# Rotor phases as outer products on TensorE, with casts, one partial sum and the output gate rearranged

**Profiler page.** How to read it: one execution, slowest core, us unless ns; L and a number is a source line. 1 busy time by engine, 2 the same in 40 slices (tenths; PEclk the granted TensorE clock), 3 DMA queues, 4 the chain that set the end, 5 groups by cost and what they waited for, 6 DMA issues and landing times.

```text
span 71.9 us, 1153 instructions; the slowest of 8 cores (70.7 to 71.9 us)
## 1 busy us (share of the span) xinstructions
PE 60.6 (84%) x305; PEld 45.1 (63%) x305; DVE 60.8 (85%) x143; ACT 58.4 (81%) x148; POOL 58.4 (81%) x66
## 2 busy tenths in 40 slices
PE   3999699479999995999999999997899959789500
PEld 1334366256675792989549868994599939489400
DVE  3089949999999999989999999999989999699350
ACT  3405548939999999999999989999999989999100
POOL 6909649997999999999998799999999989990000
PEclk9999999999999999999999999999999999999997
DMA  0519799981000000000000000000000000000013
GB/s 0 155 36 182 138 270 219 306 266 41 0 5 0 0 14 0 0 0 0 0 0 0 0 0 5 0 0 0 9 0 0 5 0 0 0 0 0 0 36 109
DMA packets 4326, 3.23 MB, mean 45 GB/s; under 512 B 352, under 2 KB 3680, under 8 KB 4320
## 3 DMA queue, kind: packets, MB, share of 16 engines
q1 hardware_dynamic: 4176, 3.15, 16.9%
q10 hardware_dynamic: 144, 0.02, 0.2%
HBM read 2.90 MB, written 0.26 MB: 44 GB/s over the span
## 4 chain that ended last, share of the span: by engine, by line
ACT 29%; PE 25%; DVE 19%; DMA 11%; issue 9%; SPq 1%; DVEq 0%; ACTq 0%
DMA wv_in<-w_v_dram 7%; PE psum L795 7%; ACT w_part L599 6%; PE psum L737 6%; PE psum L781 5%; DMA xt<-x_dram 4%; ACT h_sq L623 4%; DVE assoc L383 3%; PE psum L833 3%; ACT hT L627 3%; DVE turn_r L336 3%; PE psum L773 2%; PE psum L812 2%; ACT outer L592 2%; DVE psum L376 2%
## 5 line engine op out<-in xcount | busy, mean ns | idle before, releaser
L279 POOL TENSOR_TENSOR assoc<-assoc,trig 128x1024 f32<-128x1024 f32 x7 | 16.6, 2376 | 1.0 <-DVE assoc L388 0.9
L267 POOL TENSOR_TENSOR turned<-pos_s,rot 128x512 f32<-128x512 f32 x8 | 10.2, 1278 | 0.3
L599 ACT ACTIVATE w_part<-wo,coef 128x128 f32<-128x128 f32 x32 | 10.2, 422 | 0.0
L383 DVE TENSOR_TENSOR_SCAN assoc<-psum,assoc 128x255 f32<-128x255 f32 x16 | 10.0, 668 | 0.0
L285 POOL TENSOR_TENSOR assoc<-assoc 128x512 f32<-128x512 f32 x7 | 9.0, 1279 | 0.5
L773 PE MATMUL psum<-w_part,y 128*128 128x256 f32 x32 | 8.2, 385 | 0.9 <-POOL y L274 0.9
L781 PEld LDWEIGHTS psum<-wo,assoc 128*128 128x128 f32 x60 | 8.0, 196 | 0.4
L781 PE MATMUL psum<-wo,assoc 128*128 128x128 f32 x60 | 8.2, 280 | 0.0
L730 PE MATMUL psum<-warm_pe 128*128 128x512 bf16 x16 | 6.1, 562 | 1.2 <-DVE warm_pe L442 1.2
L376 DVE SCALAR_TENSOR_TENSOR psum<-psum,par,trig 128x512 f32<-128x512 f32 x8 | 6.0, 756 | 0.8 <-ACT trig L577 0.2
L773 PEld LDWEIGHTS psum<-w_part,y 128*128 128x128 f32 x32 | 5.6, 190 | 1.6 <-POOL y L274 1.1
(11 more groups left out here) (139 smaller groups left out, 171.6 us busy)
## 6 DMA issues: line engine op xcount, KB each, us to landing
wv_in<-w_v_dram SPq DMA_DIRECT2D x2, 256.0 KB, 6.1
wo<-w_o_dram SPq DMA_DIRECT2D x2, 256.0 KB, 7.3
wvt<-w_v_t_dram SPq DMA_DIRECT2D x1, 512.0 KB, 9.4
xt<-x_dram SPq DMA_DIRECT2D x1, 256.0 KB, 2.9
wk_in<-w_k_dram SPq DMA_DIRECT2D x1, 256.0 KB, 9.5
wu_in<-w_up_t_dram SPq DMA_DIRECT2D x1, 256.0 KB, 7.1
wd_in<-w_down_t_dram SPq DMA_DIRECT2D x1, 256.0 KB, 7.2
out_dram<-res SPq DMA_DIRECT2D x2, 128.0 KB, 2.2
```

Source lines behind the costliest of these rows:

```text
L267: nc.gpsimd.tensor_tensor(turned[:, :, :, :], pos_s[:, c % 2, :, :].unsqueeze(2).broadcast_to((P, 2, 2, NL)), chunk_rotors(c).unsqueeze(1) ...
L279: nc.gpsimd.tensor_tensor(rows, rows, trig[:, c % NT, :, :], ALU.mult).then_inc(s_aprobe, 1)
L383: nc.vector.tensor_tensor_scan(row, ps_assoc[:, j, 0:L - 1], row, 0.0, ALU.add, ALU.add).then_inc(s_ascan, 1)
L599: nc.scalar.mul(w_part[:, c, n, :], wo[:, c, :], coef[:, c, n:n + 1]).then_inc(s_wpart, 1)
```

**Timings so far.**

| | before |
|---|---|
| time, median of 3 runs | 74.27 us (73.83 to 80.29) |
| the profiled execution's own time | 73.61 us |
| its span on the slowest core | 71.9 us |
| TensorE busy | 60.6 us (84%) |
| DVE busy | 60.8 us (85%) |
| ACT busy | 58.4 us (81%) |
| POOL busy | 58.4 us (81%) |
| POOL's sums of cosine and sine rows (line 285), 7 of them | 9.0 us, 1279 ns each |
| chain of waits: ACT, TensorE, DVE, DMA | 29%, 25%, 19%, 11% |

**Task.**

```python
# T = 512, DM = 128, H = 16 heads of D = 64: HD = 1024 channels
xn = layernorm(x)
k  = exp(1j * 10 * (xn @ Wk))                  # key phasors
v  = xn @ Wv
rotors = exp(1j * t[:, None, None] * freqs)    # position phasors
pos    = real(cumsum(v * rotors) * conj(rotors)) / sqrt(t + 1)
assoc  = real(cumsum(v * conj(shift(k, 1))) * k) / sqrt(t + 1)
s = (pos * gate[:, 0] + assoc * gate[:, 1]) @ Wo
h = gelu(ternary_linear(xn, w_up))             # weights to -1, 0, 1; rows divided by their rms
g = silu(ternary_linear(h, w_down))
out = x + s * g
```

**Change tried.**

- A second copy of the frequencies comes in as one row of 1024 on one partition, scaled by ACT. TensorE multiplies pieces of it with a row of 128 times (eight products of contraction length 1) into the PSUM banks that DVE filled before. Eight of the 16 warm-up products go before them, four after, four are dropped.
- On ACT, the rounding of rotor groups 2 and 3 and the cast of the last half of `w_k` move ahead of block 0's loop, and the cast of the second half of the position sums comes from DVE to ACT. On DVE the three products for the phases and a copy of the times vanish, and the subtractions move ahead. The load of the last half of `w_k` goes ahead of that of `w_v_t`.
- Block 5 is not summed on POOL: TensorE projects its cosine and sine rows by twice as many products. Block 6 is summed in two halves.
- At the tail, three squares move ahead of the last block's sines, the copy of the parts ahead of the square root, the reciprocal behind the last scan, and POOL gates the even tiles in place of ACT.

```diff
+UNSUMMED = (5,)
...
             def sum_probed(c):
+                if c in UNSUMMED:
+                    return
                 pool.wait_ge(s_aprobe, c + 1)
...
+                for cols in (slice(0, T),) if c < CB - 2 else (slice(0, L), slice(L, T)):
+                    nc.gpsimd.tensor_tensor(rows[:, COS, cols], rows[:, COS, cols], rows[:, SIN, cols], ALU.add).then_inc(s_asummed, 1)
...
+            pool.wait_ge(s_silu, 2)
+            nc.gpsimd.tensor_tensor(parity(gt[:, :, :], EVEN), parity(gt[:, :, :], EVEN), parity(inv_sqrt_t.unsqueeze(2).broadcast_to((P, R, DM)), EVEN), ALU.mult).then_inc(s_gate[EVEN], 1)
...
-            dve.wait_ge(s_tps, 1)
-            rotor_turns(1)
             rotor_r(0)
...
-            rotor_turns(2)
-            coefficients()
+            rotor_r(1)
+            rotor_r(2)
...
-            rotor_turns(3)
-            rotor_r(1)
+            coefficients()
+            rotor_r(3)
...
-                if c == 0:
-                    rotor_r(2)
-                    rotor_r(3)
...
             act.dma_start(par[:, :], params).then_inc(s_par, 16)
+            act.dma_start(freqs[:, :], freq_row).then_inc(s_freqs, 16)
...
+            act.wait_ge(s_freqs, 16)
+            nc.scalar.mul(freqs[:, :], freqs[:, :], 1.0 / TWO_PI).then_inc(s_tfreqs, 1)
             rotor_n(0)
             rotor_n(1)
             rotor_trig(0)
             k_high(0)
+            rotor_n(2)
+            rotor_n(3)
...
             whole(1)
+            act.wait_ge(s_tr_pd, 2)
+            nc.scalar.copy(xpd[0][:, L:T], ps_tiles[1]).then_inc(s_pdhi[1], 1)
             rotor_abs(1)
             rotor_trig(1)
+            k_high(2)
             whole(2)
             key_trig(1)
             outer_scaled(0)
-            k_high(2)
-            rotor_n(2)
-            rotor_n(3)
             for c in range(CB):
+                if c == 5:
+                    for r in range(1, R):
+                        squares(r)
...
                 if c == 6:
                     act.wait_ge(s_trig, through(CB - 1))
                     nc.scalar.copy(ps_probe, trig[:, (CB - 1) % NT, :, 0:L]).then_inc(s_probe, 1)
+                    act.wait_ge(s_parts, CB)
+                    nc.scalar.copy(parts[:, :, :].rearrange("p n m -> p (n m)"), ps_parts).then_inc(s_copied, 1)
                     act.wait_ge(s_hss, R)
...
-                    act.wait_ge(s_parts, CB)
-                    nc.scalar.copy(parts[:, :, :].rearrange("p n m -> p (n m)"), ps_parts).then_inc(s_copied, 1)
...
+            def rotor_turns(g):
+                first, stop = ROTOR_GROUPS[g]
+                blocks = range((first - PH_END) // NL, (stop - PH_END) // NL)
+                for n, c in enumerate(blocks):
+                    last_product = nc.tensor.matmul(ps_turns[g][:, n * NL:(n + 1) * NL], freqs[:, c * P:(c + 1) * P], t_row[:, :], start=True, stop=True)
+                last_product.then_inc(s_rturns, 1)
...
-            warm_up(WARMERS)
+            warm_up(WARMERS - 8)
+            pe.wait_ge(s_trow, 1)
+            pe.wait_ge(s_tfreqs, 1)
+            for g in (1, 2, 3):
+                rotor_turns(g)
+            warm_up(4)
...
             for r in range(R):
                 spread(r)
+            project_parity(CB - 2, EVEN)
             pe.wait_ge(s_last, 1)
             project_assoc(CB - 1, EVEN, last, 2)
-            project_summed(CB - 2)
+            project_parity(CB - 2, ODD)
```

More of the change, by code:

```diff
@@ L94, in of_time, with build @@
     return row.rearrange("p (e l a) -> p e a l", e=2, a=2)[:, r % 2, r // 2, :]
-def build(nc, x, params, w_k, w_v, w_v_t, w_o, w_up_t, w_down_t, out):
+def build(nc, x, params, freq_row, w_k, w_v, w_v_t, w_o, w_up_t, w_down_t, out):
     ctx = ExitStack()
@@ L110, in build @@
         ones, neg_ones = sb("ones", [P, P]), sb("neg_ones", [P, P])
-        t_row = sb("t_row", [P, NL])
+        t_row, freqs = sb("t_row", [1, NL]), sb("freqs", [1, C])
         xt, xn = sb("xt", [P, R, DM]), sb("xn", [P, R, DM])
@@ L171, in build @@
         ps_turns = (ps_pd, ps_share, ps_parts, ps_total)
-        ps_times = ps_v[:, 0:NL]
         ps_out = ps_total.rearrange("p (r m) -> p r m", m=DM)
-        s_x, s_par, s_wvt, s_wu, s_wd = (sem(n) for n in ("x_in", "params_in", "w_v_t_in", "w_up_in", "w_down_in"))
+        s_x, s_par, s_freqs, s_wvt, s_wu, s_wd = (sem(n) for n in ("x_in", "params_in", "freqs_in", "w_v_t_in", "w_up_in", "w_down_in"))
         s_wk, s_wv, s_wo = ([sem(f"{name}_in_{n}") for n in range(count)] for name, count in (("w_k", 3), ("w_v", 2), ("w_o", 2)))
@@ L178, in build @@
         s_stats, s_aggr, s_veps, s_rstd, s_q = (sem(n) for n in ("stats_done", "aggr_done", "var_eps_done", "rstd_done", "q_steps"))
-        s_xn, s_tr_xn, s_tr_pd, s_xhi, s_xlo, s_pdhi, s_pdlo = (sem(n) for n in ("xn_done", "xn_transposed", "xn_sums_transposed", "xnT_hi", "xnT_lo", "xpd_hi", "xpd_lo"))
+        s_xn, s_tr_xn, s_tr_pd, s_xhi, s_xlo, s_pdlo = (sem(n) for n in ("xn_done", "xn_transposed", "xn_sums_transposed", "xnT_hi", "xnT_lo", "xpd_lo"))
+        s_pdhi = [sem(f"xpd_hi_{n}") for n in range(2)]
         s_wkhi, s_wklo, s_wvhi, s_wvlo = (sem(n) for n in ("w_k_hi", "w_k_lo", "w_v_hi", "w_v_lo"))
-        s_tps, s_freq, s_rx, s_rn, s_rr, s_rabs, s_rsin, s_rot, s_coef = (sem(n) for n in ("t_row_in_psum", "freq_turns_done", "rotor_turns", "rotor_n", "rotor_r", "rotor_abs", "rotor_sin", "rotor_done", "coef_done"))
+        s_tfreqs, s_freq, s_rx, s_rturns, s_rn, s_rr, s_rabs, s_rsin, s_rot, s_coef = (sem(n) for n in ("freq_row_turns_done", "freq_turns_done", "phase_turns", "chunk_turns", "rotor_n", "rotor_r", "rotor_abs", "rotor_sin", "rotor_done", "coef_done"))
         s_wlag, s_wpart, s_lag, s_lagged = (sem(n) for n in ("w_lag_done", "w_part_done", "lag_done", "lags_copied"))
@@ L185, in build @@
         s_hss, s_hroot, s_heps, s_rinv = (sem(n) for n in ("h_sumsq", "h_root", "h_rms_eps", "h_rinv"))
-        s_down, s_silu, s_gate = (sem(n) for n in ("down_done", "silu_done", "gate_done"))
+        s_down, s_silu = (sem(n) for n in ("down_done", "silu_done"))
+        s_gate = [sem(f"gate_{name}_done") for name in ("even", "odd")]
         s_k, s_n, s_r, s_abs, s_sin, s_trig = (sem(n) for n in ("k_done", "turn_n_done", "turn_r_done", "abs_done", "sin_done", "trig_done"))
@@ L234, in _ @@
                 sp.dma_start(wo[:, blocks, :], w_o.rearrange("(a p) m -> p a m", p=P)[:, blocks, :]).then_inc(s_wo[n], 16)
+            sp.dma_start(piece(wk_in, 2), piece(w_k, 2)).then_inc(s_wk[2], 16)
             sp.dma_start(wvt[:, :, :], w_v_t.rearrange("(a p) d -> p a d", p=P)).then_inc(s_wvt, 16)
-            sp.dma_start(piece(wk_in, 2), piece(w_k, 2)).then_inc(s_wk[2], 16)
             sp.dma_start(half_of(wv_in, 1), half_of(w_v, 1)).then_inc(s_wv[1], 16)
@@ L281, in sum_probed @@
             def sum_probed(c):
+                if c in UNSUMMED:
+                    return
                 pool.wait_ge(s_aprobe, c + 1)
                 rows = assoc[:, c % NP, :, :, :].rearrange("p j e l -> p j (e l)")
-                nc.gpsimd.tensor_tensor(rows[:, COS, :], rows[:, COS, :], rows[:, SIN, :], ALU.add).then_inc(s_asummed, 1)
+                for cols in (slice(0, T),) if c < CB - 2 else (slice(0, L), slice(L, T)):
+                    nc.gpsimd.tensor_tensor(rows[:, COS, cols], rows[:, COS, cols], rows[:, SIN, cols], ALU.add).then_inc(s_asummed, 1)
             def input_rms():
@@ L409, in coefficients @@
                 nc.vector.scalar_tensor_tensor(coef[:, :, 4:7], phases_of(COS)[:, :, 2:NPH], -1.0, gates.broadcast_to((P, CB, 3)), ALU.mult, ALU.mult).then_inc(s_coef, 1)
[L411 to L417, removed]
             def rotor_r(g):
@@ L436, in split_sums @@
                 cols = slice(a * L, (a + 1) * L)
-                dve.wait_ge(s_tr_pd, a + 1)
-                nc.vector.tensor_copy(xpd[0][:, cols], ps_tiles[a]).then_inc(s_pdhi, 1)
-                dve.wait_ge(s_pdhi, a + 1)
+                if a == 0:
+                    dve.wait_ge(s_tr_pd, 1)
+                    nc.vector.tensor_copy(xpd[0][:, cols], ps_tiles[a]).then_inc(s_pdhi[0], 1)
+                dve.wait_ge(s_pdhi[a], 1)
                 nc.vector.tensor_tensor(xpd[1][:, cols], ps_tiles[a], xpd[0][:, cols].bitcast(F32), ALU.subtract).then_inc(s_pdlo, 1)
             nc.vector.memset(warm_pe[:, :], 0.0).then_inc(s_warm, 1)
-            dve.wait_ge(s_trow, 1)
-            nc.vector.tensor_copy(ps_times, t_row[:, :]).then_inc(s_tps, 1)
             dve.wait_ge(s_x, 16)
@@ L489, in _ @@
                     ternary(1)
-                if c == 7:
-                    dve.wait_ge(s_heps, 1)
-                    nc.vector.reciprocal(h_rinv[:, :], h_rms[:, 2, :]).then_inc(s_rinv, 1)
                 scan_assoc(c)
@@ L518, in _ @@
                     nc.vector.reciprocal(q, rms).then_inc(s_q, 1)
+            dve.wait_ge(s_heps, 1)
+            nc.vector.reciprocal(h_rinv[:, :], h_rms[:, 2, :]).then_inc(s_rinv, 1)
             odd_rows = assoc[:, (CB - 1) % NP, :, ODD, :]
```

(38 more changed lines are left out.)

**Predicted.** No single engine was taken to bound the kernel; the work is handed round. The front's 0.3 us and the tail together took 1.2 us off about 74.0 us, giving 72.8 us, range 71.4 to 74.1 us.

**Outcome.** Run time went up by 4.3%.

The change makes the kernel slower: 77.20 us median (77.13 to 77.29, 4 runs) against 74.66 us before (73.83 to 80.29, 4 runs). The ratio is 1.0429, with a 95% interval of 1.0387 to 1.0472. The ratio compares fast executions alone and leaves out slow ones such as that of 80.29 us; by it the time before is about 74.0 us (77.20 / 1.0429).

The account below looks back on a forecast made before the run.

Parts of the forecast that it names:

- the first edge: At the start: the load of the values' weights decides, ACT idles 1.29 us for it, and this stays where it is.
- the other case: At the start: outer products wait for the scaled row at the lower clock, 75.6 us; slower by over 2% has chance 0.05.
- The slack: At the start: 1.29 us, which transposes and first keys about 2 us later would exceed, carrying the loss through all blocks.
- DVE's saving would mostly turn into waiting before block 2: Before block 2: most of DVE's savings lie off the path, only the 0.34 us cast on the chain; DVE idles instead.
- The 0.3 us from the cast that left DVE at block 0: At the front: DVE's cast of 0.34 us lies on the chain; 0.3 us is gained and carried along to the tail.
- The tail's gain of about 1 us: At the tail: parts' copy leaves the square root's queue, spreading starts about 1 us earlier, final product 66.5 us, before 67.68.

**Why the prediction was wrong.**

The prediction was 72.8 us, a gain of 1.2 us; the time is 77.20 us, about 3.2 us more than the kernel before. The main cause of the loss is the eight one-row outer products at the head of TensorE's list, and the low TensorE clock that came with them. On the slowest core they put off TensorE's transposes by 3.1 us, and about 2 us of the loss are the clock. With the phase part alone put into the kernel before, the ratio was 1.0429, the same as that of the whole change; with it alone undone, the ratio was 1.0024 (0.9987 to 1.0060). The phase part here means the outer products and warm-up products, the scaled frequency row, and the roundings and subtractions of rotor groups that move with them.

**That the first edge stays where it is: wrong, and this is the step that failed.** The prediction took the load of the values' weights as what decides the start, and its sum had no term for the outer products in front of TensorE's transposes. It did name the other case (products waiting for the scaled frequency row at the lower clock, transposes about 2 us late, 75.6 us), and gave slower a chance of 0.05. The low clock and the late transposes of that case came on four of the eight cores in the profile, and by the spans on four or five in each run; since the slowest core is the time, they set it every time. The wait for the row did not: on the slowest core the row was ready at 4.76 us and the eight warm-up products ahead ended at 4.83 us. There the transposes began at 10.27 us, 3.1 us later than the 7.13 us before: the outer products took 3.75 us from 4.91 us on, and the four warm-up products behind them 1.7 us. The slack read from ACT's 1.29 us wait for that load took up only 0.3 us of it: block 0's odd binding (DVE's product of the block's values with its key phasors at the odd positions) came 2.85 us later, at 16.21 against 13.36 us.

**How much of it is the clock.** The products of the slowest core ran at 1.2 GHz, by the 0.42 us between its warm-up products of 512 columns. With the frequency row padded by 127 zero rows, so that the same products contract over 128, the four warm-up products took 0.86 to 0.87 us from the first to the transposes (2.4 GHz) on all eight cores, and the kernel took 74.62 us, 2.05 us less than the 76.67 us of the phase part alone on the same chip. It also holds the rest of the change, which by itself did not differ from the kernel before beyond the noise (73.77 against 73.56 us). About 2 us of 3.1 us are thus the clock. The kernel before took 73.56 us on that chip, so 1.06 us remain, with transposes still up to 1.1 us later than when the phase part is undone. The products themselves cost no more for having 128 rows: at the high clock the 16 instructions took 2.02 us in either form. The Trainium skill, "TensorE: Matmul & The Clock Gate", section "LDWEIGHTS (loading the stationary operand)", says that a weight load's time depends on its columns and not on its rows. The trace agrees: at the high clock the 16 weight loads of these products took 1.86 us with one row and with 128.

One more row shows the clock falling behind one-row products that had started at the high level. It is core 5 of the changed kernel, in stretches of 2 us (start:end, length, busy us, granted clock, DMA share, GB/s):

```profile
core 5: us, PE busy (x), PEclk, DMA share, GB/s
6.00:8.00 2.00, 2.00 (x16) 1.00 0.92 182
8.00:10.00 2.00, 1.86 (x9) 0.55 0.88 235
10.00:12.00 2.00, 2.00 (x10) 0.60 0.98 284
12.00:14.00 2.00, 2.00 (x10) 1.00 1.08 309
```

TensorE was busy through these stretches, yet the clock fell to the 1.2 GHz level between 8 and 12 us, after the one-row products, which began at 5.24 us and took 2.02 us. Its keys were 0.21 us apart, at 256 columns each. With 128 rows the same core's granted clock stayed at 1.00 from 4 to 14 us, and its keys were 0.12 us apart. On two of the eight cores of the changed kernel the clock rose during the one-row products and stayed high (keys 0.12 us apart), so one row does not bring the low level every time; it depends on something that differs from core to core, which stays open. The two cores where it fell back ended no more than 0.3 us behind those two (72.7 against 72.4 and 72.6 us): what cost the time was that it had not risen during the products on the other four.

**That DVE's saving would mostly turn into waiting before block 2: right.** In the changed kernel DVE stands still for 1.27 us for block 2's values, which wait behind the two stretches of eight lag products on TensorE; the second of them took 0.57 us more than before, at the granted clock of 0.81. With the phase part alone, at a clock of 1.00 there, blocks 0 to 1 came 0.71 us closer together on the slowest core (odd binding to odd binding, 8.20 to 7.49 us), and blocks 1 to 2 moved 0.68 us further apart (6.14 to 6.82 us).

**The 0.3 us from the cast that left DVE at block 0: not seen in the time.** With everything but the phase part in place, the slowest core took 47.78 us from block 0's to block 7's odd binding, 0.16 us less than before, and the time did not fall.

**The tail's gain of about 1 us: wrong.** The prediction read ACT's copy of the chunk parts (the sums that are spread to the positions at the end) as standing behind the square root. It did in ACT's list, but TensorE's products that make the parts ended only at 62.39 us before (61.36 + 1.03), 0.15 us ahead of the copy at 62.54 us:

```profile
61.36 1.03 PE L773 MATMUL psum<-w_part,y 128*128 128x256 f32 x4
```

One engine's list hid a second condition that was met nearly as late. With the phase part undone, the copy did come earlier, 0.54 us behind block 7's odd binding and not 1.24 us, because the change also puts the parts' products ahead of block 5's projection. But the spreading of the parts to the positions then stood behind that projection, now 16 products and 2.04 us, and started 2.22 us behind the binding against 1.86 us before. The first product with the gate came 6.56 us behind it, against 6.38 us before. With block 5 summed on POOL again the spreading came 1.74 us behind the binding, but the product with the gate still 6.35 us, because silu and the gate on POOL were ready no sooner (6.24 us behind the binding, against 6.14 us with block 5 unsummed). Silu itself starts later than it did: 4.83 us behind the binding with the phase part undone, against 3.12 us before, as the square root and its table load now stand behind the copy. What the tail's own parts (silu's order, POOL's gate, the moved reciprocal) are worth one by one was not tried.

**What the rest of the change costs in the whole.** With the phase part undone the ratio was 1.0024 (0.9987 to 1.0060), so the rest alone neither costs nor gains anything that the runs can tell. In the whole change a granted clock of 0.81 appears in the profile on all eight cores, for about 15 us on one die and 9 us on the other, from 22 to 26 us on, and stretches the second lag products from 2.58 to 3.15 us. It is not the main cause: the phase part alone has the same ratio with a clock of 1.00 there. It is not free either: blocks 1 to 2 took 7.35 us on the slowest core, against 6.82 us with the phase part alone. The late cores' mean granted clock was 0.953 to 0.983 in all four runs of the changed kernel and 0.994 to 1.000 in those of the phase part alone, so it probably came in each of the four. Why it came there and not elsewhere, though one kernel differs only in the 127 zero rows, stays open; the chips may also differ.

**What to carry to other kernels.**

Warm-up products that are replaced by real work need not be replaced in kind: look at the spacing of equal products behind them on every core, not only on the slowest core of the kernel before, because one late core sets the time. Work that moves to the head of an in-order list stands in the way of all behind it; give it a term of its own in the sum, at the clock that the first rows show, and put it behind the work that the other engines wait for. When a copy is to gain by leaving one engine's queue, look up when its data are ready, for the gain ends there.

**What the hardware showed that was not expected.**

- With one-row products TensorE's clock stayed at the 1.2 GHz level on four of the eight cores of the changed kernel and fell back to it on two, although TensorE was nearly always busy on the latter (1.86 to 2.00 of every 2 us on core 5); with 127 zero rows added, it rose on all eight and was still up at the keys (0.12 us apart).
- The granted-clock column reads 1.00 on cores that ran at the 1.2 GHz level from the start; only the spacing (0.42 us for 512 columns, 0.21 us for 256) showed it.
- The granted clock of 0.81 on all cores, in stretches of 4 us on the slowest core of the changed kernel:

```profile
20.00:24.00 4.00, 4.00 (x14) 1.00 0.00 0
24.00:28.00 4.00, 4.00 (x13) 0.81 0.01 4
28.00:32.00 4.00, 4.00 (x22) 0.81 0.02 4
```

The Trainium skill, "TensorE: Matmul & The Clock Gate", section "Seeing it yourself", names a peak-current limiter that takes a whole die to 13/16 of the clock, which is 0.8125. The 0.81 agrees with that level, and it held for about 15 us on all four cores of one die and about 9 us on all four of the other; no run here shows what set it off.
